# A four-block vision tower on one core: each feed-forward's last pair multiplied image by image into two PSUM banks of its own

## The chip, the cores and the metric

The kernel runs on one core of a Trainium2 chip. A core has five engines with an instruction stream each: TensorE (PE) for matmuls, VectorE (DVE), ScalarE (ACT), GpSimd (POOL), and SyncE (SP), which here issues DMAs. They meet only at semaphores. The metric is the device time of one execution in microseconds (us); lower is better. Three runs of the kernel before took 987.06, 989.70 and 989.99 us, median 989.7.

## The reference, cut to what matters

Input x is 32 images of 128 tokens by 192 features. Five blocks follow each other, each with a residual except the first:

```
h = conv over 7 tokens, 192x192 projection, layernorm, relu          (x)
h = h + causal self-attention with 12 heads, projected 2304 -> 192    (layernorm(h))
h = h + feed-forward 0 (class tokens go to gated experts)             (layernorm(h))
h = h + self-attention with 12 heads of 16                            (layernorm(h))
h = h + gelu(layernorm(h) @ W1 + b1) @ W2                             feed-forward 1
```

A feed-forward widens 192 features to 768, applies the exact gelu, and comes back to 192. In feed-forward 0 the first six tokens of each image take experts instead; the patch tokens take the same form as feed-forward 1, with a bias b2 after W2. All in float32.

## The kernel before, in words

The program has four phases: `mixing_phase` (the first two blocks), `feed_forward_phase` for feed-forward 0, `attention_phase`, and `feed_forward_phase` for feed-forward 1. Each phase is a `Block`: every engine's stream for the phase is written out in Python order, and at the block's end all five engines meet at a barrier (L892 in the profile) before any of them goes on to the next phase. So a phase lasts as long as its latest engine. `h` stays in SBUF as [128 tokens, 32 images, 192 features] throughout.

`feed_forward_phase(nc, io, keep, n)` is called twice; `first` is true for feed-forward 0. It walks over 16 pairs u of two images (256 tokens, `T2`). The program's tile names carry the suffix `_f`. For a pair:

- DVE (`normalise`, `centre`) and POOL (`rstd_of`) normalise two images; PE (`transpose_x`, L1348) turns them; DVE (`split_x`) splits the result into a rounded high part and a remainder.
- PE (`hidden`, L1359 to L1363): 30 matmuls of 256 columns write the 768 hidden features into three PSUM banks `hid_ps[0..2]`.
- ACT (`gelu`, L1276 and L1281) takes the gelu out of each bank into `gf` and its rounded copy into `gh` (semaphore `g_hi`); DVE (`low_gelu`, L1110) makes the remainder `gl` (`g_lo`).
- PE (`project`, L1374 and L1380): 12 matmuls of `gh` against 384 columns (W2's high and low part side by side), six for each image, then 12 of `gl` against 192 columns, six for each image. They accumulate in `out_ps`, one bank for each image. Before the first one PE waits for `h_added >= u`, that is until the pair before has been taken out of the same two banks. After the last of the 24, `out_ready` goes up by one.
- DVE (`add_to_h`, L1117 and L1119): two additions of 128x384 elements (both images at once) from `out_ps` onto `h`: the left halves of the banks, then the right halves. The second raises `h_added`.
- In feed-forward 1, SP stores the pair (L1033, 192 KB) in a register loop, one DMA for each `h_added`, and waits for all 16 at the end. In feed-forward 0 nothing is stored to the output.

The work is software-pipelined by hand. In PE's step u stand `transpose_x(u + 2)`, `hidden(u + 1)` and `project(u)`. The last two steps have less: step 14 ends with `hidden(15)` and `project(14)`, step 15 has only `project(15)`. DVE's step u begins with `add_to_h(u - 1)`; the last pair's addition stands alone behind the loop. In feed-forward 0 the last DVE steps also hold work for the attention phase: `variance` (L1122 to L1126) and `centre_heads` (L1132) of its first images, and POOL follows with L1080. The banks `x_ps` (2), `hid_ps` (3), `out_ps` (2) and, in feed-forward 0, `cls_ps` (1) fill the eight PSUM banks.

Of the kernel before, what the change touches and what calls it, by code (L numbers as in the profile page):

```python
# [7 lines left out]
ALU = mybir.AluOpType  # L8
# [3 lines left out]
B, L, D = 32, 128, 192  # L12
# [4 lines left out]
PAIR = 2  # L17
NPAIR = B // PAIR
# [16 lines left out]
HJ = HID // 128  # L35
# [837 lines left out]
def store_class_tokens(sp, h, res, lo, hi, stored):  # L873

    for i in range(NCLS):
        q, t = i // 2, i % 2
        sp.dma_start(h[i:i + 1, lo:hi, :], res[B * q + lo:B * q + hi, t, :]).then_inc(stored, 16)


def feed_forward_phase(nc, io, keep, layer):  # L880
# [11 lines left out]
    with ExitStack() as ctx:  # L892
        def sb(name, shape, dt=F32):
            return ctx.enter_context(nc.sbuf_tensor(f"{name}_f{layer}", shape, dt))

        def psum(name, shape, dt=F32):
            return ctx.enter_context(nc.psum_tensor(f"{name}_f{layer}", shape, dt))

        def sem(name):
            return ctx.enter_context(nc.semaphore(f"{name}_f{layer}"))  # L900

        h, ident, nhalf = keep["h"], keep["ident"], keep["nhalf"]
        first = layer == 0
        T2 = PAIR * L

        raw1, raw2, b1, w1, w2 = keep["raw1"], keep["raw2"], keep["b1"], keep["w1"], keep["w2"]
# [4 lines left out]
        gh = [sb(f"gh{q}", [128, HJ, T2], F32R) for q in range(2)]  # L911
        gl = [sb(f"gl{q}", [128, HJ, T2], F32R) for q in range(2)]
# [23 lines left out]
        hid_ps = [psum(f"hid_ps{i}", [128, BANK]) for i in range(3)]  # L936
# [16 lines left out]
        gelu_ready = sem("gelu_ready")  # L953
        g_hi = sem("g_hi")
        g_lo = sem("g_lo")
        out_ready = sem("out_ready")
        half_added = sem("half_added")
        h_added = sem("h_added")
        stored = sem("stored")
        ATT_LOADS = 4  # L960
        cls = keep["cls"] if first else None
        if first:
            b2_added = sem("b2_added")
# [38 lines left out]
        @block.sync  # L1002
        def _(sp):
            if first:

                for i in range(NCLS):
                    q, t = i // 2, i % 2
                    sp.dma_start(cls["tok"][B * q:B * q + B, t, :], h[i:i + 1, :, :]).then_inc(tok_in, 16)
                sp.dma_start(cls["gw"][:], io["gw"].rearrange("(c p) n -> p c n", c=2)).then_inc(cls_in, 16)
                sp.dma_start(cls["a1b"][:], io["a1b"]).then_inc(cls_in, 16)  # L1010
                for e in range(NEXP):
                    sp.dma_start(cls["a1"][:, e], io["a1"][e].rearrange("(c p) f -> p c f", c=2)).then_inc(a1_in[e], 16)
                for e in range(NEXP):
                    sp.dma_start(cls["a2"][:, e], io["a2"][e].rearrange("(j p) d -> p j d", p=128)).then_inc(a2_in, 16)
                for t in range(2):
                    sp.dma_start(cls["b_high"][:, t, :], io["a2b"][3 + t:4 + t].to_broadcast([3 * B, D])).then_inc(cls_in, 16)
                for q in range(3):
                    sp.dma_start(cls["b_low"][B * q:B * q + B, :], io["a2b"][q:q + 1].to_broadcast([B, D])).then_inc(cls_in, 16)

                for key in ("wq", "wk", "wv", "wo"):  # L1020
                    sp.dma_start(att[key][:], io[f"att_{key}"]).then_inc(att_in, 16)
                sp.wait_ge(att_in, 16 * ATT_LOADS)
                sp.wait_ge(cls_in, 16 * 7)
                sp.wait_ge(a2_in, 16 * NEXP)
                sp.wait_ge(res_ready, 1)
                sp.wait_ge(h_added, BREAK)
                store_class_tokens(sp, h, res, 0, BREAK * PAIR, res_stored)
                sp.wait_ge(res_stored, 16 * NCLS)
            else:
                out_v = io["out"].rearrange("b l d -> l b d")  # L1030
                with sp.Fori(0, NPAIR) as u:
                    sp.wait_ge(h_added, u + 1)
                    sp.dma_start(out_v[:, bass.ds(u * PAIR, PAIR), :], h[:, bass.ds(u * PAIR, PAIR), :]).then_inc(stored, 16)  # L1033
                sp.wait_ge(stored, 16 * NPAIR)

        @block.gpsimd
        def _(pool):
# [46 lines left out]
        def _(dve):  # L1084
# [27 lines left out]
            def add_to_h(u):  # L1112
                if first:
                    dve.wait_ge(b2_added, u + 1)
                dve.wait_ge(out_ready, u + 1)
                hp = h[:, bass.ds(u * PAIR, PAIR), :] if not isinstance(u, int) else h[:, u * PAIR:u * PAIR + PAIR, :]
                nc.vector.tensor_tensor(hp, out_ps[:, :, 0:D], hp, ALU.add).then_inc(half_added, 1)  # L1117
                dve.wait_ge(half_added, u + 1)
                nc.vector.tensor_tensor(hp, out_ps[:, :, D:2 * D], hp, ALU.add).then_inc(h_added, 1)  # L1119

            def variance(k):
                nc.vector.bn_stats(a_stats[:], h[:, k, :])  # L1122
                dve.drain()
                nc.vector.bn_aggr(a_mv[:, k % 2], a_stats[:]).then_inc(aggr_step, 1)
                dve.wait_ge(aggr_step, k + 1)
                nc.vector.tensor_scalar(a_mv[:, k % 2, 1:2], a_mv[:, k % 2, 1:2], EPS_LN, None, ALU.add).then_inc(var_ready, 1)  # L1126
# [109 lines left out]
            for u in range(2, NPAIR):  # L1236
# [21 lines left out]
                if first and u == NPAIR - 1:  # L1258
                    centre_heads(2)
                    variance(3)  # L1260
            add_to_h(NPAIR - 1)

        @block.scalar
        def _(act):
# [74 lines left out]
        def _(pe):  # L1339
            def transpose_x(u, q):  # L1340
                if u >= NORMED:
                    pe.wait_ge(ends_ready, u + 1 - NORMED)
                if u > 1 + SPLIT:
                    pe.wait_ge(xs_lo_ready, u - 1 - SPLIT)
                for i in range(PAIR):
                    for c in range(2):
                        at = T2 * c + L * i
                        ins = nc.tensor.transpose(x_ps[q][:, at:at + L], xf[q][:, i, L * c:L * c + L], ident[:])  # L1348
                ins.then_inc(x_in_bank, 1)
# [17 lines left out]
            def project(u, q):  # L1367
                pe.wait_ge(g_hi, u * 3 + 3)
                if not (isinstance(u, int) and u == 0):
                    pe.wait_ge(h_added, u)  # L1370
                for i in range(PAIR):
                    t = slice(L * i, L * i + L)
                    for c in range(HJ):
                        nc.tensor.matmul(out_ps[:, i, 0:2 * D], gh[q][:, c, t], w2[:, c].rearrange("f s d -> f (s d)"),  # L1374
                                         start=(c == 0), stop=False, skip_group_check=True)
                pe.wait_ge(g_lo, u * 3 + 3)
                for i in range(PAIR):
                    t = slice(L * i, L * i + L)
                    for c in range(HJ):
                        ins = nc.tensor.matmul(out_ps[:, i, 0:D], gl[q][:, c, t], w2[:, c, 0, :], start=False,  # L1380
                                               stop=(c == HJ - 1), skip_group_check=True)
                ins.then_inc(out_ready, 1)

            def transpose_classes():
                pe.wait_ge(c_xf_ready, 2)
                for t in range(2):
                    for c in range(2):
                        at = (2 * c + t) * R
                        ins = nc.tensor.transpose(xt_ps[:, at:at + R], c_xf[:, t, DC * c:DC * c + DC], ident[0:R, 0:R])
                ins.then_inc(xt_in_bank, 1)  # L1390
# [55 lines left out]
            def step(u, q, ahead2, ahead1):  # L1446
                if ahead2:
                    transpose_x(u + 2, q)
                if ahead1:
                    hidden(u + 1, 1 - q)  # L1450
                unit = 2 * (u - UNIT0)
                if first and 0 <= unit < 2 * NEXP:
                    class_hidden(unit)
                project(u, q)
                if first and u == UNIT0 - 2:
                    transpose_classes()
                if first and u == UNIT0 - 1:
                    class_logits()
                if first and 0 <= unit < 2 * NEXP:
                    class_hidden(unit + 1)  # L1460
                if first and u == LOW_AT:
                    class_low()
                if first and u == HIGH_AT:
                    class_high()
                if first and u == FOLD_AT:
                    fold_scores()
                if first and u == FOLD_AT + 1:
                    fold_outputs()
# [549 lines left out]
```

## Time and profile before

| | before |
|---|---|
| time, median of 3 runs (range) | 989.7 us (987.06 to 989.99) |
| the profiled execution's own time | 986.65 us |
| its span, first to last instruction | 984.8 us |
| mean granted TensorE clock | 0.99 |
| PE busy, with 9194 matmuls | 935.9 us (95%) |
| DVE busy | 744.6 us (76%) |
| ACT busy | 587.9 us (60%) |
| POOL busy | 355.1 us (36%) |

The table is the profile's first part. The busy share is an average over the whole span; PE's slices show 9 or full nearly everywhere, with the first slices, the start of each phase and the last slice lower. Times in the rows are counted from the span's start. In the timeline a row gives start, duration, engine, line, operation, tiles and count; the bracket is the idle time of the engine before it and what ended it. PE and PEld are the matmuls and the weight loads beside them. A matmul's duration includes the way of its last column out to PSUM, so consecutive matmuls overlap in the rows, and a group of rows ends later than PE is free for the next.

### The profile page before, as it was taken

What the parts mean: (1) busy time and instruction counts of PE and PEld (TensorE: products, weight loads), DVE (VectorE), ACT (ScalarE), POOL (GpSimd) and SP (SyncE); (2) the same over time, 40 slices, a digit from 0 to 9 for tenths busy, and PEclk for the clock granted to TensorE, in tenths of its full rate; (3) what the DMA queues carried; (4) which work ended last, traced back from release to release, by engine and by line L of the source; (5) the groups of instructions that cost most, each with busy time, mean ns of one, the idle gap of its engine ahead of it and who ended that gap; (6) DMA issues with size and microseconds to landing.
All of it is one profiled execution on the core that took longest, in us unless ns stands there. A gap on an engine that the chain in (4) does not pass through costs nothing. (4 is left out here: it accounts for less than half of the span.)

```text
span 984.8 us, 23877 instructions
## 1 busy us (share of the span) xinstructions
PE 935.9 (95%) x9194; PEld 828.6 (84%) x9194; DVE 744.6 (76%) x2231; ACT 587.9 (60%) x1826; POOL 355.1 (36%) x279
## 2 busy tenths in 40 slices
PE   3889999999999999999999899997999999899997
PEld 2678888888888887888888899997888888699997
DVE  7887788888888877866846866564788888687874
ACT  2565775756756656576565466352666676575663
POOL 2356678667655443544623221231101121021110
PEclk9999999999999999999999999998999999999999
DMA  7658968977870000000004700001100000000101
GB/s 185 153 123 154 180 120 173 180 145 158 168 145 10 2 1 2 2 1 2 2 1 87 191 1 2 1 6 34 28 2 3 3 2 3 2 17 25 33 25 33
DMA packets 29131, 59.24 MB, mean 60 GB/s; under 512 B 3430, under 2 KB 20890, under 8 KB 28764
## 3 DMA queue, kind: packets, MB, share of 16 engines
q0 software_dynamic: 7056, 38.54, 19.8%
q1 hardware_dynamic: 21964, 19.18, 8.0%
q8 instruction: 74, 1.21, 0.5%
q14 instruction: 37, 0.30, 0.1%
HBM read 54.27 MB, written 3.15 MB: 58 GB/s over the span
## 5 line engine op out<-in xcount | busy, mean ns | idle before, releaser
L612 ACT ACTIVATE probs<-s_ps,nmax 128x128 f32<-128x128 f32 x384 | 141.5, 435 | 3.6 <-DVE nmax L411 3.4
L1276 ACT ACTIVATE gf_f<-hid_ps_f,b 128x256 f32<-128x256 f32 x192 | 79.7, 466 | 81.9 <-PE hid_ps_f L1363 80.6
L606 ACT ACTIVATE probs_t<-ring 128x512 f32<-128x512 f32 x96 | 50.4, 597 | 128.8 <-PE ring L760 128.8
L284 POOL TENSOR_TENSOR rstd<-mv,nhalf 128x1 f32<-128x1 f32 x32 | 59.9, 1871 | 159.9 <-DVE mv L373 159.9
L411 DVE CUSTOM_DVE_ANT_0 s_ps<-s_ps,mask 128x128 f32<-128x128 f32 x384 | 99.0, 320 | 14.7 <-PE s_ps L734 13.6
L298 POOL TENSOR_TENSOR probs<-probs,rinv 128x1536 f32<-128x1536 f32 x32 | 91.6, 2863 | 45.6 <-DVE rinv L419 45.6
L612 ACT ACTIVATION_READ_ACCUMULATOR probs<-s_ps,nmax 128x1 f32 x384 | 105.6, 275 | 0.0
L357 DVE SCALAR_TENSOR_TENSOR conv<-x_pad,taps,conv 96x512 f32<-96x512 f32 (+1 forms) x108 | 102.0, 965 | 1.8 <-ACT conv L628 1.8
L1040 POOL TENSOR_TENSOR rstd_f<-mv_f,nhalf 128x2 f32<-128x2 f32 x28 | 28.4, 1013 | 192.6 <-DVE mv_f L1092 192.6
L620 ACT ACTIVATE g<-ring 128x512 f32<-128x512 f32 (+1 forms) x160 | 93.0, 609 | 1.6 <-PE ring L774 1.6
L1110 DVE TENSOR_TENSOR gl_f<-gf_f,gh_f 128x512 fp32r<-128x512 f32 x96 | 66.7, 701 | 36.0 <-ACT gh_f L1281 34.8
L1716 ACT ACTIVATE probs_t_a<-bank_a 128x384 f32<-128x384 f32 x128 | 55.6, 490 | 54.0 <-PE bank_a L1769 54.0
L1614 DVE TENSOR_REDUCE nmax_a<-bank_a 128x3 f32<-128x384 f32 x128 | 62.4, 552 | 22.5 <-PE bank_a L1754 22.5
L1374 PE MATMUL out_ps_f<-w,gh_f 128*128 128x384 f32 x384 | 73.2, 339 | 3.8 <-DVE h L1119 3.1
L783 PE MATMUL o_ps<-g,probs_t 128*64 128x192 f32 x768 | 69.5, 330 | 0.0
L1374 PEld LDWEIGHTS out_ps_f<-w,gh_f 128*128 128x128 f32 x384 | 65.8, 188 | 4.2 <-issue 3.4
L734 PE MATMUL s_ps<-ys,xt 128*64 128x256 f32 (+1 forms) x768 | 68.6, 327 | 0.2 <-issue 0.2
L779 PE MATMUL o_ps<-g,probs_t 128*128 128x192 f32 x384 | 67.6, 326 | 1.0 <-ACT probs_t L606 1.0
L770 PE MATMUL ring<-w,xs_hi 128*128 128x512 f32 (+1 forms) x160 | 63.1, 395 | 2.8 <-DVE w L563 1.4
L292 POOL TENSOR_TENSOR ys_half<-xt,wqk 128x1024 f32<-128x1024 f32 x32 | 61.2, 1912 | 12.1 <-ACT xt L598 12.1
L734 PEld LDWEIGHTS s_ps<-ys,xt 128*64 128x64 f32 x768 | 51.1, 138 | 15.9 <-issue 1.4
L783 PEld LDWEIGHTS o_ps<-g,probs_t 128*64 128x64 f32 x768 | 52.3, 137 | 13.2 <-issue 7.2
(222 smaller groups left out, 2586.0 us busy)
## 6 DMA issues: line engine op xcount, KB each, us to landing
wte_acc<-in_wte POOLq DMA_DIRECT2D x49, 768.0 KB, 10.4
cls_a<-in_a SPq DMA_DIRECT2D x10, 576.0 KB, 10.9
out<-h SPq DMA_DIRECT2D x16, 192.0 KB, 2.0
x_pad<-in_x SPq DMA_DIRECT2D x2, 768.0 KB, 16.2
g<-in_w_o SPq DMA_DIRECT2D x1, 1152.0 KB, 6.3
g<-in_w_o SPq DMA_DIRECT2D x2, 576.0 KB, 9.7
raw<-in_ffn_w SPq DMA_DIRECT2D x2, 576.0 KB, 5.9
x_pad<-in_x SPq DMA_DIRECT2D x4, 192.0 KB, 6.8
```

The costliest lines, as they stand in the source:

```text
L298: nc.gpsimd.tensor_tensor(probs[:, q], probs[:, q], rinv[:, q, :, None].to_broadcast([L, H, L]), ALU.mult).then_inc(probs_ready, 1)
L357: nc.vector.scalar_tensor_tensor(dst, x_pad[:, c, slots, t:t + L], taps[:, c, t:t + 1], dst, ALU.mult, ALU.add).then_inc(conv_step, 1)
L411: ins = nc.vector.tensor_tensor_reduce(head, head, mask[:, i // 2, :], 1.0, 3e38, ALU.add, ALU.min, nmax[:, q, HG * j + i:HG * j + i + 1])
L612: ins = nc.scalar.activation(probs[:, q, i, :], s_ps[:, j, L * (i % HG):L * (i % HG) + L], ACT.Exp, bias=nmax[:, q, i:i + 1], scale=-1.0, ...
L620: nc.scalar.activation(g[q][:, lo:hi], ring[G_BANK[j]][:, 0:hi - lo], ACT.Copy).then_inc(bank_free[G_BANK[j]], 1)
L734: return nc.tensor.matmul(dst[:, lo:lo + 2, 0:keys], x[:, queries], y[:, lo:lo + 2, 0:keys], start=start, stop=not start, skip_group_check ...
L770: nc.tensor.matmul(dst, xs_hi[q][:, 0, :], w3[:, HI, lo:hi], start=True, stop=False)
L779: nc.tensor.matmul(o_ps[:, 0:D], probs_t[:, j, :], g[q][:, D * j:D * j + D], start=(j == 0), stop=False, skip_group_check=True)
L783: ins = nc.tensor.matmul(o_ps[rows, 0:D], probs_t[:, j, queries], g[q][:, D * j:D * j + D], start=False, stop=(j == H - 1), skip_group_che ...
L1110: nc.vector.tensor_tensor(gl[q][:, c], gf[:, c], f32(gh[q][:, c]), ALU.subtract).then_inc(g_lo, 1)
L1276: ins = nc.scalar.activation(gf[:, c, :], hid_ps[i][:, T2 * (c % 2):T2 * (c % 2) + T2], ACT.Gelu, bias=b1[:, c:c + 1])
L1374: nc.tensor.matmul(out_ps[:, i, 0:2 * D], gh[q][:, c, t], w2[:, c].rearrange("f s d -> f (s d)"), start=(c == 0), stop=False, skip_group_c ...
```

## The change

The last pair of each feed-forward (u = 15) gets a projection of its own, `project_last`. It writes image 0 into `hid_ps[0]` and image 1 into `hid_ps[1]` instead of `out_ps`. It waits for `gelu_ready` and `g_hi` of the pair, and no longer for `h_added`. The order is by image: six `gh` and six `gl` matmuls for image 0, then six and six for image 1, with `out_ready` raised after each image. DVE adds each image by itself (`add_last`: two additions of 128x192). SP's loop in feed-forward 1 runs over 15 pairs; the last pair is stored by two DMAs of 96 KB, each behind its image's `h_added`, written without registers. Both feed-forwards take the change, the stores only the second.

```diff
--- before.py
+++ after.py
@@ -1028,10 +1028,13 @@
                 sp.wait_ge(res_stored, 16 * NCLS)
             else:
                 out_v = io["out"].rearrange("b l d -> l b d")
-                with sp.Fori(0, NPAIR) as u:
+                with sp.Fori(0, NPAIR - 1) as u:
                     sp.wait_ge(h_added, u + 1)
                     sp.dma_start(out_v[:, bass.ds(u * PAIR, PAIR), :], h[:, bass.ds(u * PAIR, PAIR), :]).then_inc(stored, 16)
-                sp.wait_ge(stored, 16 * NPAIR)
+                for i in range(PAIR):
+                    sp.wait_ge(h_added, NPAIR + i)
+                    sp.dma_start(out_v[:, B - PAIR + i, :], h[:, B - PAIR + i, :]).then_inc(stored, 16)
+                sp.wait_ge(stored, 16 * (NPAIR - 1 + PAIR))
 
         @block.gpsimd
         def _(pool):
@@ -1117,6 +1120,15 @@
                 nc.vector.tensor_tensor(hp, out_ps[:, :, 0:D], hp, ALU.add).then_inc(half_added, 1)
                 dve.wait_ge(half_added, u + 1)
                 nc.vector.tensor_tensor(hp, out_ps[:, :, D:2 * D], hp, ALU.add).then_inc(h_added, 1)
+
+            def add_last(i):
+                if first:
+                    dve.wait_ge(b2_added, NPAIR)
+                dve.wait_ge(out_ready, NPAIR + i)
+                hi = h[:, B - PAIR + i, :]
+                nc.vector.tensor_tensor(hi, hid_ps[i][:, 0:D], hi, ALU.add).then_inc(half_added, 1)
+                dve.wait_ge(half_added, NPAIR + i)
+                nc.vector.tensor_tensor(hi, hid_ps[i][:, D:2 * D], hi, ALU.add).then_inc(h_added, 1)
 
             def variance(k):
                 nc.vector.bn_stats(a_stats[:], h[:, k, :])
@@ -1258,7 +1270,8 @@
                 if first and u == NPAIR - 1:
                     centre_heads(2)
                     variance(3)
-            add_to_h(NPAIR - 1)
+            for i in range(PAIR):
+                add_last(i)
 
         @block.scalar
         def _(act):
@@ -1381,6 +1394,21 @@
                                                stop=(c == HJ - 1), skip_group_check=True)
                 ins.then_inc(out_ready, 1)
 
+            def project_last(u, q):
+                pe.wait_ge(gelu_ready, u * 3 + 3)
+                pe.wait_ge(g_hi, u * 3 + 3)
+                for i in range(PAIR):
+                    t = slice(L * i, L * i + L)
+                    for c in range(HJ):
+                        nc.tensor.matmul(hid_ps[i][:, 0:2 * D], gh[q][:, c, t], w2[:, c].rearrange("f s d -> f (s d)"),
+                                         start=(c == 0), stop=False, skip_group_check=True)
+                    if i == 0:
+                        pe.wait_ge(g_lo, u * 3 + 3)
+                    for c in range(HJ):
+                        ins = nc.tensor.matmul(hid_ps[i][:, 0:D], gl[q][:, c, t], w2[:, c, 0, :], start=False,
+                                               stop=(c == HJ - 1), skip_group_check=True)
+                    ins.then_inc(out_ready, 1)
+
             def transpose_classes():
                 pe.wait_ge(c_xf_ready, 2)
                 for t in range(2):
@@ -1451,7 +1479,10 @@
                 unit = 2 * (u - UNIT0)
                 if first and 0 <= unit < 2 * NEXP:
                     class_hidden(unit)
-                project(u, q)
+                if u < NPAIR - 1:
+                    project(u, q)
+                else:
+                    project_last(u, q)
                 if first and u == UNIT0 - 2:
                     transpose_classes()
                 if first and u == UNIT0 - 1:
```

PE's stream at the end of feed-forward 1, before (`out_ps_f` is the two-bank accumulator, `w` here is W2; the first two rows are the end of pair 14's projection):

```order
L1380 MATMUL out_ps_f<-w,gl_f 128x192 [waits g_lo_f1]
L1380 MATMUL out_ps_f<-w,gl_f 128x192 x11
L1374 MATMUL out_ps_f<-w,gh_f 128x384 [waits h_added_f1,g_hi_f1]
L1374 MATMUL out_ps_f<-w,gh_f 128x384 x11
L892 UNCONDITIONAL_BRANCH
```

The same place now, from the last rows of pair 14's projection on (L1393 is before's L1380):

```order
L1393 MATMUL out_ps_f<-w,gl_f 128x192 x11
L1403 MATMUL hid_ps_f<-w,gh_f 128x384 [waits g_hi_f1,gelu_ready_f1]
L1403 MATMUL hid_ps_f<-w,gh_f 128x384 x5
L1408 MATMUL hid_ps_f<-w,gl_f 128x192 [waits g_lo_f1]
L1408 MATMUL hid_ps_f<-w,gl_f 128x192 x5
L1403 MATMUL hid_ps_f<-w,gh_f 128x384 x6
L1408 MATMUL hid_ps_f<-w,gl_f 128x192 x6
L892 UNCONDITIONAL_BRANCH
```

The wait for `h_added_f1` is gone from the last pair, the 24 matmuls are the same in number and size, and they stand in two halves. Feed-forward 0 has the same rows with `_f0`.

DVE's stream at the end of feed-forward 0, before (from the last step's attention work on):

```order
L1132 TENSOR_SCALAR xp_a<-h,mv_a,rstd_a 128x12x16 [waits rstd_ready_a,set_up_f0]
L1122 BN_STATS stats_a<-h 128x6
L1124 BN_AGGR mv_a<-stats_a 128x2
L1126 TENSOR_SCALAR mv_a<-mv_a 128x1 [waits aggr_step_a]
L1117 TENSOR_TENSOR h<-out_ps_f,h 128x384 [waits out_ready_f0,b2_added_f0]
L1119 TENSOR_TENSOR h<-out_ps_f,h 128x384 [waits half_added_f0]
L892 UNCONDITIONAL_BRANCH
```

The same place now (L1144 and L1134 to L1138 are before's L1132 and L1122 to L1126):

```order
L1144 TENSOR_SCALAR xp_a<-h,mv_a,rstd_a 128x12x16 [waits rstd_ready_a,set_up_f0]
L1134 BN_STATS stats_a<-h 128x6
L1136 BN_AGGR mv_a<-stats_a 128x2
L1138 TENSOR_SCALAR mv_a<-mv_a 128x1 [waits aggr_step_a]
L1129 TENSOR_TENSOR h<-hid_ps_f,h 128x192 [waits out_ready_f0,b2_added_f0]
L1131 TENSOR_TENSOR h<-hid_ps_f,h 128x192 [waits half_added_f0]
L1129 TENSOR_TENSOR h<-hid_ps_f,h 128x192 [waits out_ready_f0,b2_added_f0]
L1131 TENSOR_TENSOR h<-hid_ps_f,h 128x192 [waits half_added_f0]
L892 UNCONDITIONAL_BRANCH
```

Two additions of 384 columns became four of 192, two for each image; what stands ahead of them did not move.

## Rows read from the trace of the kernel before

**Rows 1.** Timeline, end of feed-forward 1 (pair 14 at 972.44, pair 15 at 977.37).

```profile
973.92 0.63 ACT L1281 ACTIVATE gh_f<-gf_f 128x512 fp32r<-128x512 f32 x1
...
974.56 1.48 PE L1380 MATMUL out_ps_f<-w,gl_f 128*128 128x192 f32 x12
974.59 0.69 DVE L1110 TENSOR_TENSOR gl_f<-gf_f,gh_f 128x512 fp32r<-128x512 f32 x1 [0.70 <-ACT gh_f L1281]
...
976.67 0.56 DVE L1119 TENSOR_TENSOR h<-out_ps_f,h 128x384 f32<-128x384 f32 x1
...
977.37 2.35 PE L1374 MATMUL out_ps_f<-w,gh_f 128*128 128x384 f32 x12 [1.33 <-DVE h L1119]
...
979.56 1.48 PE L1380 MATMUL out_ps_f<-w,gl_f 128*128 128x192 f32 x12
981.08 0.56 DVE L1117 TENSOR_TENSOR h<-out_ps_f,h 128x384 f32<-128x384 f32 x1 [3.85 <-PE out_ps_f L1380]
981.67 0.56 DVE L1119 TENSOR_TENSOR h<-out_ps_f,h 128x384 f32<-128x384 f32 x1
```

**Rows 2.** Timeline, the last store of SP.

```profile
982.44 0.38 SPq L1033 DMA_DIRECT2D out<-h  x1
```

**Rows 3.** Timeline, end of feed-forward 0 and first matmul of attention.

```profile
671.59 1.48 PE L1380 MATMUL out_ps_f<-w,gl_f 128*128 128x192 f32 x12
...
674.13 0.56 DVE L1119 TENSOR_TENSOR h<-out_ps_f,h 128x384 f32<-128x384 f32 x1
...
674.83 2.33 PE L1374 MATMUL out_ps_f<-w,gh_f 128*128 128x384 f32 x12 [1.77 <-DVE h L1119]
...
675.53 0.15 DVE L1126 TENSOR_SCALAR mv_a<-mv_a 128x1 f32<-128x1 f32 x1
...
677.00 1.48 PE L1380 MATMUL out_ps_f<-w,gl_f 128*128 128x192 f32 x12
...
679.18 0.56 DVE L1119 TENSOR_TENSOR h<-out_ps_f,h 128x384 f32<-128x384 f32 x1
...
680.06 0.52 PE L1791 MATMUL bank_a<-ident,xp_a 128*128 128x128 f32 x3 [1.58 <-PEq L892]
```

**Rows 4.** Chain that ended last, 960 to 985: start, time until the next piece, what.

```profile
965.60 2.11 PE out_ps_f L1374 x12
967.71 1.32 PE out_ps_f L1380 x12
...
977.37 2.35 PE out_ps_f L1374 x12
```

**Rows 5.** Instructions of L1619 (attention's addition onto h): min/median/max ns.

```profile
L1619 DVE TENSOR_TENSOR h<-bank_a,h x32: 347/358/359, 709.6 to 859.9; 128x192 f32<-128x192 f32 x32
```

**Rows 6.** Instructions of L1033 on SP's queue, min/median/max ns.

```profile
L1033 SPq FUSED_REGOPS  x16: 74/74/89, 874.9 to 982.3; - x16
L1033 SPq MOVE out<-h x16: 29/29/38, 875.0 to 982.4; - x16
...
DMA to landing us min/median/max: 2.0/2.0/2.0
```

**Rows 7.** Windows, last store: busy by engine, clock granted, DMA share, GB/s.

```profile
983.60:983.80 0.20, 0.00 (x0) 0.00 (x0) 0.00 (x0) 0.00 (x0) 0.00 (x0) 1.00 1.04 326
```

**Rows 8.** Windows of 1 us at attention's start: busy PE, PEld, DVE, ACT, POOL, clock.

```profile
680.00:681.00 1.00, 0.52 (x3) 0.31 (x3) 0.00 (x0) 0.39 (x1) 0.00 (x0) 1.00 0.00 0
681.00:682.00 1.00, 0.75 (x4) 0.78 (x5) 0.00 (x0) 0.10 (x1) 0.00 (x0) 0.62 0.10 23
...
691.00:692.00 1.00, 1.00 (x31) 0.88 (x24) 0.70 (x2) 0.00 (x0) 0.00 (x0) 0.76 0.80 221
```

**Rows 9.** Timeline of PE, attention's scores of three images.

```profile
689.57 1.66 PE L1754 MATMUL bank_a<-kt_a,qt_a 32*128 32x128 f32 x24
...
699.49 0.95 PE L1754 MATMUL bank_a<-kt_a,qt_a 32*128 32x128 f32 x24 [0.49 <-DVE on_a L1637]
...
704.31 0.95 PE L1754 MATMUL bank_a<-kt_a,qt_a 32*128 32x128 f32 x24 [0.28 <-DVE on_a L1637]
```

## The prediction

> **What bounds the kernel now.** I read the page first. PE is busy for 95% of the span, and the chain that ended last consists of PE pieces nearly throughout. So time can be won in two ways: PE has less to do, or it stands still less. The change leaves all matmuls as they are, so I looked for its idle time around the two last pairs, in the timeline. At the end of feed-forward 1 PE finishes pair 14 and then stands still for 1.33 us until the second of DVE's additions is done; the releaser in the bracket is DVE L1119 [rows 1]. After pair 15's last matmul come two additions on an otherwise idle chip, SP's register work, the issue of the last store at 982.44 [rows 2] and its landing. At the end of feed-forward 0 the same wait is 1.77 us long, and the attention phase's first matmul, at 680.06, follows the last addition (679.18 + 0.56 = 679.74) by 0.32 us [rows 3]. These are two places where all engines wait for one chain. What is shortened there shortens the whole run, unless something else is late there.
>
> **Removed: PE's wait for the banks.** What ends it now is `h_added`. What could be late next are the gelu parts of pair 15. `gh` is complete at 973.92 + 0.63 = 974.55 and `gl` at 974.59 + 0.69 = 975.28 [rows 1]; the added wait for `gelu_ready` is older than `gh`, since ACT makes `gh` from it. When could PE go on? In the undisturbed stream the chain gives 2.11 us for twelve `gh` matmuls and 1.32 us for twelve `gl` ones until the next work starts [rows 4]. Pair 14's `gl` group starts at 974.56, so pair 15 can start at 975.88 instead of 977.37: 1.49 us earlier, with `gh` 1.33 us and `gl` 0.60 us ready before that. In feed-forward 0 it is 671.59 + 1.32 = 672.91 instead of 674.83: 1.92 us [rows 3].
>
> **The matmuls by image.** Before, the last pair takes 2.19 us from its first `gh` to its first `gl` matmul in feed-forward 1 (977.37 to 979.56) and 2.17 us in feed-forward 0 [rows 1, 3]; a pair that follows other matmuls takes 2.11 us [rows 4]. The restart costs 0.08 and 0.06 us, and goes. The split adds one change more from `gl` to `gh` matmuls in mid-stream. No row shows this change alone; 2.11 us for twelve of 384 columns straight behind other matmuls shows nothing lost at the start of a group. I take 0, with 0 to 0.1 us each as the bound, the upper end from the restart. In feed-forward 1 the last result is then there at 975.88 + 2.11 + 1.48 = 979.47, and DVE starts 0.04 us later as before (981.08 against 979.56 + 1.48 = 981.04 [rows 1]), at 979.51. In feed-forward 0 it is 672.91 + 3.59 = 676.50, and with the 0.11 us of before (679.18 less one addition of 0.59 is 678.59, against 678.48) 676.61.
>
> **The additions.** Image 0 has its results after half the stream, 1.72 us, and 0.16 us of way out: at 977.76 in feed-forward 1, where DVE has been free since about 977.23 (976.67 + 0.56). Its two additions fit into the 1.75 us until image 1. In feed-forward 0 DVE still has attention work until 675.53 + 0.15 = 675.68 [rows 3]; image 0's additions take until 676.4, before the 676.61 at which image 1 is ready. The margin is only 0.2 us, but a miss costs no more than it is missed by. What is left on the path is image 1: two additions of 128x192. The same operation of this shape, bank plus `h`, takes 347 to 359 ns in the attention phase, beside a busy PE [rows 5]; of 128x384 it takes 560 ns [rows 1]. Two times 0.20 us is 0.40 us less in each phase. In feed-forward 1 `h` is complete at 979.51 + 0.74 = 980.25 instead of 982.23, in feed-forward 0 at 677.35 instead of 679.74. No other engine takes its place there: POOL's last work hangs on DVE's at 675.68, and ACT ends earlier.
>
> **The stores.** The last two DMAs have no register work ahead: 74 + 29 ns, 0.10 us [rows 6]. The last one moves 96 KB instead of 192 KB. At the 326 GB/s of the window [rows 7] 196,608 bytes take 0.60 us, half of them 0.30 us; the rest of the 2.0 us to landing is fixed. I take 0.30 us, bounds 0 (the landing does not move) and 0.30. Image 0's store is issued at about 978.7, after pair 14's (ready since 977.23, landed 2.0 us later), and has 1.6 us before the last one needs the queue; SP takes 0.38 us for an issue [rows 2]. So one issue more is covered; without cover it would cost that 0.38 us.
> The rows speak of a landing of 2.0 us at 192 KB. The Trainium skill ("DMA: Bandwidth & Descriptors", Rules for kernel authors) says to coalesce small transfers, and that splitting one over disjoint halves brings nothing, as both run on the same engines; its fit in "Anatomy of one DMA" has a fixed part of about 2 us and bytes over 436 GB/s. By that fit, an estimate, the last store would save 0.23 us instead of 0.30, and two stores one behind the other would lose. Here the first leaves while PE is still multiplying, so the rule does not bite as long as they are 1.6 us apart.
>
> **Sum.** Feed-forward 0: 1.92 + 0.06 + 0.40 = 2.38, by the end times 679.74 - 677.35 = 2.39. Feed-forward 1: 982.23 - 980.25 = 1.98, plus 0.10 and 0.30: 2.38. Together 4.8 us; with the bounds 4.2 to 4.8. Against the profiled execution, 986.65 us, that gives 981.9. But that execution was quicker than all three timed runs, by 3.0 us against their median. The four times of before lie in two groups, 987 and 990, and have a mean of 988.35. I put the forecast in the middle: 988.35 - 4.8 = 983.6 us. The spread of before is half as large as the gain, so the likeliest case's own range is 981 to 986.
>
> **The rivals.**
> *Only one end counts* (10%). The attention phase may start earlier and give it back, if its first images hang on something that did not move. For it: its first 10 us are not full. Against it: its first matmul follows the barrier, POOL's work for it is ready, and SP's loads of that phase are issued behind the same barrier, so they move along. Left is 2.4 us: 986.0.
> *The clock stays up* (12%). The granted clock falls to half in the window 681 to 682 and is back in 691 to 692 [rows 8]. Ahead of it PE stood still for 1.77 us, then for 1.58 us and then only worked in pieces [rows 3]. The first of these gaps goes. If that were enough, attention's first groups would run at full rate: the scores take 1.66 us at half and 0.95 us at full clock [rows 9]. The stretch at half clock lasts some 10 us; were PE alone on the path in it, full clock would save 5 us, but PE also waits for ACT and DVE there (0.75 us busy in the window from 681). I take 3 us as an estimate: 980.6. Against it: the second gap and the thin work behind it stay.
> The Trainium skill ("TensorE: Matmul & The Clock Gate", Part 1) has the clock throttled by default and released by activity; by that, a fuller stretch ahead speaks for this case and against the next.
> *The clock stays down longer* (5%, the case on the other side). The place is the same. An image of attention takes 704.31 - 699.49 = 4.82 us at full clock with PE full; at half it would take up to twice that. One image more at half clock costs up to 4.8 us and eats the whole gain: 988.4. Slower by over 0.3% it becomes from 1.6 images on, two would give 993. For it speaks only that the work shifts by 2.4 us against whatever sets the clock.
> *Nothing is gained* (5%): PE starts pair 15 no earlier because the gelu side, not the banks, holds it, or image order makes PE stall between the halves. The 0.60 us by which `gl` is early speak against: 988.4.
>
> **How the numbers follow.** Forecast 68%, one end 10%, clock up 12%, clock down 5%, nothing 5%. The range 980.3 to 987.3 takes in the forecast with its spread, the one-end case and nearly all of the clock-up case. A difference of 0.3%, 3.0 us, is about what a measurement of this kernel can tell. The forecast's 4.8 us lies beyond it, but with a spread of 3 us between runs some 7% of it would read as no change. Faster: 0.63 + 0.03 + 0.12 = 0.78. No change: 0.05 from the forecast, 0.07 from one end, 0.02 and 0.04 from the last two: 0.18. Slower: 0.04.
>
> **What would show it.** Right: pair 15's first matmul in both phases without a bracket, some 1.3 us after the start of pair 14's `gl` group; two additions of 0.36 us each behind the last matmul; the attention phase's first matmul near 677.7; the last store issued near 980.4; a span near 980. Wrong: a bracket ahead of pair 15's matmuls or between its halves; a landing of 2.0 us still; a half clock over a longer or shorter stretch than 681 to 691; or a start of attention that is earlier while its fifth image is not.

## The result, and the profile after

The changed kernel takes 980.2 us (median of 4, 979.06 to 981.01) beside 989.04 us of the kernel before (median of 4, 987.06 to 989.99); ratio 0.9914, 95% interval 0.9894 to 0.9934. It is faster, by 8.8 us between these medians, where 4.8 us had been worked out. The measured time lies 0.1 us under the lower end of the stated range. Later runs, many of them, bring the gain down to 6.7 us. At equal granted clock 5.0 us of it are left, beside the 4.8 us worked out; the rest goes with the clock.

The profiled executions are 986.65 us (span 984.8) and 981.01 us (span 979.2), 5.6 us apart. Timeline of the changed kernel, end of feed-forward 0; it answers to [rows 3]:

```profile
670.90 1.48 PE L1393 MATMUL out_ps_f<-w,gl_f 128*128 128x192 f32 x12
...
672.22 1.23 PE L1403 MATMUL hid_ps_f<-w,gh_f 128*128 128x384 f32 x6
...
673.28 0.81 PE L1408 MATMUL hid_ps_f<-w,gl_f 128*128 128x192 f32 x6
...
673.93 1.24 PE L1403 MATMUL hid_ps_f<-w,gh_f 128*128 128x384 f32 x6
...
674.92 0.36 DVE L1129 TENSOR_TENSOR h<-hid_ps_f,h 128x192 f32<-128x192 f32 x1
675.01 0.81 PE L1408 MATMUL hid_ps_f<-w,gl_f 128*128 128x192 f32 x6
...
675.92 0.36 DVE L1129 TENSOR_TENSOR h<-hid_ps_f,h 128x192 f32<-128x192 f32 x1 [0.26 <-PE hid_ps_f L1408]
676.32 0.36 DVE L1131 TENSOR_TENSOR h<-hid_ps_f,h 128x192 f32<-128x192 f32 x1
...
676.99 0.52 PE L1822 MATMUL bank_a<-ident,xp_a 128*128 128x128 f32 x3 [1.18 <-PEq L892]
```

No row of pair 15's matmuls has a bracket: PE goes from pair 14 to image 0 and on to image 1 without standing still. Pair 15 starts 1.32 us after the start of pair 14's `gl` group. DVE is free 0.26 us before image 1's results, so image 0's additions are just covered (predicted: 0.2 us). From the start of pair 14's `gl` group to attention's first matmul it was 680.06 - 671.59 = 8.47 us and is 6.09 us: 2.38 us less, the predicted 2.38.

The same view, end of feed-forward 1, answering to [rows 1, 2]:

```profile
971.43 1.48 PE L1393 MATMUL out_ps_f<-w,gl_f 128*128 128x192 f32 x12
...
972.75 1.24 PE L1403 MATMUL hid_ps_f<-w,gh_f 128*128 128x384 f32 x6
...
975.46 2.09 SPq L1036 DMA_DIRECT2D out<-h  x2
975.56 0.81 PE L1408 MATMUL hid_ps_f<-w,gl_f 128*128 128x192 f32 x6
976.40 0.36 DVE L1129 TENSOR_TENSOR h<-hid_ps_f,h 128x192 f32<-128x192 f32 x1 [0.97 <-PE hid_ps_f L1408]
976.79 0.36 DVE L1131 TENSOR_TENSOR h<-hid_ps_f,h 128x192 f32<-128x192 f32 x1
```

And the instructions of L1036, the two new stores:

```profile
L1036 SPq DMA_DIRECT2D out<-h x2: 368/368/369, 975.5 to 977.2; - x2
...
DMA to landing us min/median/max: 1.6/1.6/1.7
```

From the start of pair 14's `gl` group to the span's end it was 984.8 - 974.56 = 10.24 us and is 979.2 - 971.43 = 7.77 us: 2.47 us less, predicted 2.38. The two stores land 1.6 to 1.7 us after their issue instead of 2.0 us [rows 6]. Between these two ends nothing moved: attention's first matmul to pair 14's `gl` group of feed-forward 1 takes 294.50 us before and 294.44 us after. What is left of the 5.6 us is 0.69 us ahead of feed-forward 0's end (671.59 and 670.90), in code that is the same in both. There one row differs; the same window of 5 us in before and then in after (columns: us, busy PE, PEld, DVE, ACT, POOL, granted clock, DMA share, GB/s):

```profile
550.00:555.00 5.00, 4.92 (x30) 4.92 (x31) 3.73 (x9) 1.60 (x4) 0.00 (x0) 0.66 1.10 326
```

```profile
550.00:555.00 5.00, 5.00 (x42) 5.00 (x43) 4.11 (x10) 2.74 (x7) 0.00 (x0) 1.00 1.10 327
```

In the same 5 us the profiled execution of before has a granted clock of 0.66 and gets 30 matmuls through, that of after has 1.00 and gets 42. PE stands still for 2.5 us ahead of that place in both, so whether the clock falls there differs from execution to execution of the same code. That is the first sign of where the rest of the 8.8 us may be.

### The profile page after: what moved, and what is told of

Read it like the earlier page. It is cut to its first block and busy times, and to the rows that moved or that the text cites. A ratio compares the mean times of both kernels' runs of the same rounds, so it can differ in the third digit from the quotient of the medians.

```text
span 979.2 us, 23878 instructions
## 1 busy us (share of the span) xinstructions
PE 932.7 (95%) x9194; PEld 825.9 (84%) x9194; DVE 745.1 (76%) x2235; ACT 587.2 (60%) x1826; POOL 356.4 (36%) x279
## 5 line engine op out<-in xcount | busy, mean ns | idle before, releaser
L1387 PE MATMUL out_ps_f<-w,gh_f 128*128 128x384 f32 x360 | 68.5, 339 | 0.6 <-ACT gh_f L1294 0.6
L779 PEld LDWEIGHTS o_ps<-g,probs_t 128*128 128x128 f32 x384 | 61.8, 189 | 1.2 <-issue 1.2
```

Source lines behind the costliest of these rows:

```text
L779: nc.tensor.matmul(o_ps[:, 0:D], probs_t[:, j, :], g[q][:, D * j:D * j + D], start=(j == 0), stop=False, skip_group_check=True)
```

## The experiments

Every execution comes with the mean granted clock of its span. That turned out to be the key, so the runs are read together here. The kernel before was executed 80 times beside the experiments: 982.1 to 990.1 us, mean 987.2, standard deviation 1.8. Its time follows its clock: in the first 63 of them, the 12 at a mean clock of 0.986 have a mean of 989.8 us, the 13 at 0.991 one of 985.6. A fit over the 179 executions of the table below, with one slope and one level for each kernel, gives 0.69 us for each 0.001 of mean clock and leaves 0.6 us unexplained in one execution. So each kernel has two numbers: its mean difference from before, and its difference at equal clock, which the fit knows to 0.2 us (standard error; 0.3 us for kernels with six executions). The last column is the prediction's path sum for the part of the change that it has.

| kernel | executions | mean us | mean clock | from before | at equal clock | by the path |
|---|---|---|---|---|---|---|
| before | 80 | 987.2 | 0.9895 | | | |
| changed (three sets) | 16 | 980.6 | 0.9919 | -6.7 | -5.0 | -4.8 |
| feed-forward 0 only (two sets) | 18 | 983.6 | 0.9909 | -3.6 | -2.7 | -2.4 |
| feed-forward 1 only | 12 | 985.0 | 0.9888 | -2.2 | -2.8 | -2.4 |
| banks only | 11 | 982.2 | 0.9905 | -5.0 | -4.3 | -3.5 |
| order only | 12 | 985.9 | 0.9897 | -1.3 | -1.2 | -1.2 |
| one last store | 6 | 979.9 | 0.9938 | -7.3 | -4.3 | -4.4 |
| before, wait filled | 12 | 985.4 | 0.9923 | -1.9 | +0.1 | 0 |
| changed, filled | 6 | 978.3 | 0.9957 | -9.0 | -4.7 | -4.8 |
| changed, filled more | 6 | 978.2 | 0.9958 | -9.0 | -4.6 | -4.8 |

The profiled execution of each kernel gives the three pieces of the run that matter: A from the start of pair 14's `gl` group to attention's first matmul, B from there to the `gl` group of pair 14 in feed-forward 1, C from there to the end. "Fell" says whether the clock fell between pair 14 and the barrier, or in attention's first 12 us.

| profiled execution | A | B | C | fell before the barrier | fell at attention's start |
|---|---|---|---|---|---|
| before | 8.47 | 294.50 | 10.24 | no | yes |
| before, second | 10.05 | 294.36 | 10.30 | yes | yes |
| feed-forward 1 only | 10.05 | 294.52 | 7.81 | yes | yes |
| order only | 9.65 | 294.52 | 9.32 | yes | yes |
| before, wait filled | 8.39 | 292.56 | 10.26 | no | no |
| changed | 6.09 | 294.44 | 7.77 | no | yes |
| changed, second | 6.09 | 294.51 | 7.75 | no | yes |
| changed, third | 6.10 | 294.49 | 7.79 | no | yes |
| feed-forward 0 only | 6.10 | 294.52 | 10.25 | no | yes |
| feed-forward 0 only, second | 6.09 | 292.70 | 10.25 | no | no |
| banks only | 6.48 | 292.74 | 8.73 | no | no |
| one last store | 6.09 | 294.36 | 8.15 | no | yes |
| changed, filled | 6.28 | 291.17 | 7.81 | no | no |
| changed, filled more | 6.28 | 292.65 | 7.78 | no | no |

### The changed kernel again, the kernel before against itself

No edit. Of the changed kernel:

> The changed kernel once more, in more rounds. In the two profiled executions the rows at the two ends account for 4.85 us (2.38 and 2.47) of the 5.6 us between the spans; the timed runs showed 8.8 us between the medians. Path theory: the change is worth 4.8 us, and the rest is how many stretches of half clock an execution happens to catch; over more runs the difference comes down to 4 to 6 us. Rival (the change also removes something in the unprofiled runs, a stretch of half clock at attention's start above all): it stays at 8 us or more.

Measured: 979.84 against 987.04 us, ratio 0.9933 (0.9910 to 0.9957), 6.6 us by the ratio. It lies between the two theories. Of the kernel before:

> The kernel before, timed against itself: 0 us between the two, with their spread. It shows how far apart the runs of one kernel lie here, and its profile is a second sample of the stretches of half clock; path theory expects executions of 986 to 990 us whose clock differs with their time.

Measured: 986.91 against 987.74 us, ratio 0.9989 (0.9976 to 1.0002): 0.8 us between the medians of equal kernels with 12 and 23 executions. A difference below 1 us between two sets means nothing here. Its profile brought the discovery. Pair 15 of feed-forward 0 in it:

```profile
671.29 1.48 PE L1380 MATMUL out_ps_f<-w,gl_f 128*128 128x192 f32 x12
...
674.53 3.47 PE L1374 MATMUL out_ps_f<-w,gh_f 128*128 128x384 f32 x12 [1.77 <-DVE h L1119]
...
677.80 1.96 PE L1380 MATMUL out_ps_f<-w,gl_f 128*128 128x192 f32 x12
...
681.34 0.52 PE L1791 MATMUL bank_a<-ident,xp_a 128*128 128x128 f32 x3 [1.58 <-PEq L892]
```

The same kernel's windows there:

```profile
674.00:675.00 1.00, 0.47 (x3) 0.50 (x4) 0.94 (x3) 0.00 (x0) 0.00 (x0) 1.00 0.00 0
675.00:676.00 1.00, 1.00 (x6) 1.00 (x5) 0.34 (x2) 0.00 (x0) 0.53 (x1) 0.69 0.00 0
676.00:677.00 1.00, 1.00 (x5) 1.00 (x4) 0.00 (x0) 0.00 (x0) 0.02 (x1) 0.50 0.00 0
```

The wait is the 1.77 us of [rows 3]. But here the clock falls to half, 1.2 GHz, within a microsecond of PE's restart at 674.53, and the twelve `gh` matmuls take 3.47 us instead of 2.33. The stretch A is 1.58 us longer than in the first profile. The prediction was worked out from an execution in which this happened not to occur.

### The two halves

```diff
-                if u < NPAIR - 1:
+                if u < NPAIR - 1 or not first:      # feed-forward 0 only; "or first" for feed-forward 1 only
                     project(u, q)
...
```

DVE's additions and, in the first case, SP's loop follow suit.

> The change in feed-forward 0 alone. Path theory: 2.4 us less than before, all of it between the start of pair 15 and attention's first matmul, and passed on unchanged to the end. Clock rival: 5 us or more, since only here does the change stand ahead of the stretch at half clock.

> The change in feed-forward 1 alone, stores included. Path theory: 2.4 us less than before, as the rows of after show 2.47. Clock rival: also 2.4 us, so that the rest must come from the other half. If both halves come to 4 us or more, neither theory holds as it stands.

Measured: 983.54 and 985.48 us against 987.04, ratios 0.9975 (0.9958 to 0.9993) and 0.9979 (0.9961 to 0.9998), that is 2.5 and 2.1 us by the ratios. Both agree with 2.4 us within intervals of some 2 us to either side, and pieces A and C show them where they should be: A 6.10 and C 10.25 in the first, C 7.81 in the second. The second half keeps the wait in feed-forward 0, and there the clock fell again behind it (A 10.05).

### Banks only, order only, one store

Banks only lets the last pair accumulate in two of the `hid` banks (made one tensor of three banks for it) in the old order:

```diff
+                acc = out_ps if u < NPAIR - 1 else hid_all
+                if u == NPAIR - 1:
+                    pe.wait_ge(gelu_ready, u * 3 + 3)
-                if not (isinstance(u, int) and u == 0):
+                elif not (isinstance(u, int) and u == 0):
                     pe.wait_ge(h_added, u)
...
```

> Own banks for the last pair in both feed-forwards, but the old order (twelve and twelve), one out_ready, additions of 128x384 over both banks, one store of 192 KB. Path theory: only the wait of PE and its restart go, 1.98 + 1.57 = 3.5 us. Rival (the split by image carries the gain): 1 us or less.

Measured: 982.10 against 987.04 us, ratio 0.9951 (0.9936 to 0.9966), 4.8 us by the ratio. The pieces say 8.47 - 6.48 = 1.99 us and 10.24 - 8.73 = 1.51 us, 3.5 in all, as worked out; the timed runs show 1.3 us more than that. Order only is the changed kernel with `out_ps[:, i]` in the place of `hid_ps[i]` and the old wait:

```diff
-                pe.wait_ge(gelu_ready, u * 3 + 3)
                 pe.wait_ge(g_hi, u * 3 + 3)
+                pe.wait_ge(h_added, u)
...
```

> The order by image, the additions and the stores of the changed kernel, but in the old banks and behind the old wait for h_added. Path theory: the wait of 1.3 and 1.8 us is back and 0.40 + 0.40 us of additions and 0.45 us of store remain as gain, 1.25 us in all, about no change by a single comparison. Rival (the split carries the gain): 3.5 us or more.

Measured: 986.55 against 987.74 us, ratio 0.9977 (0.9962 to 0.9992), 2.3 us by the ratio and 1.2 between the medians. Its end, in its timeline:

```profile
978.89 1.29 PE L1403 MATMUL out_ps_f<-w,gh_f 128*128 128x384 f32 x6 [1.33 <-DVE h L1122]
...
982.60 0.36 DVE L1129 TENSOR_TENSOR h<-out_ps_f,h 128x192 f32<-128x192 f32 x1 [0.98 <-PE out_ps_f L1408]
```

The wait of 1.33 us is back, the short additions stay: C is 9.32, 0.92 us less than before. With the 1.51 of the banks that is 2.43, beside the 2.47 of the changed kernel: the parts add up. Three quarters of the gain at the ends come from the banks. The last of the three:

```diff
-                for i in range(PAIR):
-                    sp.wait_ge(h_added, NPAIR + i)
-                    sp.dma_start(out_v[:, B - PAIR + i, :], h[:, B - PAIR + i, :]).then_inc(stored, 16)
+                sp.wait_ge(h_added, NPAIR + 1)
+                sp.dma_start(out_v[:, B - PAIR:B, :], h[:, B - PAIR:B, :]).then_inc(stored, 16)
...
```

> The changed kernel with one store of 192 KB for the last pair, issued after image 1. Path theory: the landing is 2.0 us again instead of 1.6 to 1.7, 0.35 us more than the changed kernel, too little for the timed runs; the rows must show it. Rival (the fixed part decides and small stores bring nothing): the landing stays at 1.7 us.

Measured: 979.56 against 987.74 us, ratio 0.9912 (0.9893 to 0.9932). C is 8.15 instead of 7.77, so the split of the store is worth 0.38 us; in time it can't be told from the changed kernel (980.6 with a standard error of 0.4, and 979.9 with 0.6). Its store of 192 KB, by the instructions of L1035:

```profile
L1035 SPq DMA_DIRECT2D out<-h x1: 396/396/396, 978.4 to 978.4; - x1
...
DMA to landing us min/median/max: 2.0/2.0/2.0
```

It lands 2.0 us after its issue, as before, where 96 KB take 1.6 to 1.7.

### Is it the wait that brings the clock down?

The kernel before, with its wait kept, but PE busy in it. The nine matmuls write into a bank that nobody reads any more.

```diff
                 pe.wait_ge(g_hi, u * 3 + 3)
+                if first and u == NPAIR - 1:
+                    pe.wait_ge(gelu_ready, u * 3 + 3)
+                    for _ in range(9):
+                        nc.tensor.matmul(hid_ps[2][:, 0:2 * D], gh[q][:, 0, 0:128], w2[:, 0].rearrange("f s d -> f (s d)"),
+                                         start=True, stop=True)
```

> The kernel before with nine matmuls of 384 columns in PE's wait ahead of feed-forward 0's last pair, whose results nobody reads; the wait itself stays. In three of the four traces so far that keep this wait (a second one of before, order only, second half only) the clock falls to half 1 to 2 us behind it, and pair 14's gl group to attention's first matmul takes 9.65 to 10.05 us instead of 8.47; in none of the six without it. Clock-by-wait theory: standing still costs twice, so here the stretch takes 8.5 us with the clock at full until attention starts, and the kernel is 1 us quicker than before on average. Rival (the falls there are chance, the wait has no part in them): nothing gained, and a fall there in most executions.

Measured: 985.19 against 987.38 us, ratio 0.9984 (0.9966 to 1.0002), which alone doesn't tell 1 us from 0. Against all 80 executions of before its mean is 1.9 us lower with a standard error of 0.75, and at equal clock it is the same (+0.1 with 0.2): what it gains goes with the clock. Its timeline:

```profile
669.19 1.48 PE L1385 MATMUL out_ps_f<-w,gl_f 128*128 128x192 f32 x12
...
670.50 1.75 PE L1372 MATMUL hid_ps_f<-w,gh_f 128*128 128x384 f32 x9
...
672.33 2.35 PE L1379 MATMUL out_ps_f<-w,gh_f 128*128 128x384 f32 x12
...
677.58 0.52 PE L1796 MATMUL bank_a<-ident,xp_a 128*128 128x128 f32 x3 [1.58 <-PEq L892]
```

Pair 15 waits as long as before but runs at full clock (2.35 us), A is 8.39. Over all traces: where PE stands still for 1.75 to 1.77 us ahead of pair 15, the clock fell behind it in three of four; where it does not, without the wait or with it filled, in none of ten. By chance alone (3 falls among 14) all three would be in those four in about 1 case of 90; but the pattern was first noticed in ten of these fourteen, and the four new ones all lack the standstill.

The timed executions say the same with more weight: the 104 of kernels in which PE stands still there (before, feed-forward 1 only, order only) have a mean clock of 0.9894, the 63 of kernels without the wait or with it filled, and with no other fillers, one of 0.9917. The difference, 0.0022 before rounding, has a standard error of 0.0004 and is worth 1.5 us by the fit.

The Trainium skill ("TensorE: Matmul & The Clock Gate", Part 1) calls the throttled state the default, released by activity; the traces fit that, with 1.2 GHz behind a standstill of 1.77 us in three of four. So the removed wait cost its own length and, in three of these four traces, 1.6 us more behind it. By these counts that is 1.2 us on the mean. The mean clock of a whole execution can't tell this place from attention's start, where the clock also stayed up in three of the eight traces of kernels without the standstill and without other fillers (feed-forward 0 only, second; banks only; before, wait filled) and in none of the four with it; so how the 1.5 us divide between the two places is not shown.

### The changed kernel twice more, one half again

> The changed kernel a third time, for its spread. Theory now: 4.85 us by the rows at equal clock, 1.2 us more because pair 15 of feed-forward 0 no longer runs at half clock in most executions: 6 us below before, 5 to 7.5. Rival (only the 4.85 us are real, the rest was luck of the draw): 4 to 5 us.

> The change in feed-forward 0 alone, a second time. Theory now: 2.4 us at equal clock and 1.2 us from the clock, 3.6 us below before; no fall of the clock between pair 14 and the barrier in the trace. Rival (only the rows' 2.4 us): 2 to 3 us.

Measured: 981.43 and 983.32 against 987.38 us, ratios 0.9936 (0.9921 to 0.9951) and 0.9956 (0.9942 to 0.9971), 6.3 and 4.3 us by the ratios. The second interval, 2.9 to 5.7 us, leaves out the 2.4 us of the rows alone. With the earlier sets the changed kernel is 6.7 us below before (standard error 0.4) and its first half 3.6 us (0.4): the 4.85 and 2.4 us of the rows, and 1.8 and 1.2 us that go with the clock. The first half shows A 6.09 once more.

### A quicker version

The changed kernel with six unread matmuls behind feed-forward 0's last pair and eleven in the waits of attention's first steps. The six are written into `hid_ps[2]`, which nobody reads any more, the eleven into a bank that attention does not use yet:

```diff
+            def fill(n):
+                for _ in range(n):
+                    nc.tensor.matmul(bank[:, 2 * ROWS - 1, 0:2 * D], w2[:, 0, 0, 0:128], w2[:, 0].rearrange("f s d -> f (s d)"),
+                                     start=True, stop=True)
...
+                if t == FIRST:
+                    fill(3)
                 if 0 <= t + 2 < B:
                     project_q(t + 2, scored)
```

In the same way `fill(2)` stands ahead of and `fill(6)` behind `scores(0)`.

> The changed kernel with 17 more matmuls of 384 columns whose results nobody reads: six behind feed-forward 0's last pair, eleven in the waits of attention's first steps. If thin work of PE there is what brings the half clock between 678 and 688.5, the clock stays at full and up to 3 us go on top of the change. If the clock falls all the same, the fillers cost up to 1 us, or 17 x 0.32 us = 5.4 us in the worst case, where all run at half clock on the path.

Measured: 978.50 against 987.74 us, ratio 0.9897 (0.9874 to 0.9920). The filled more version puts twelve more ahead of `transpose_classes`:

> The filled kernel with twelve more unread matmuls of 384 columns in PE's wait of 2.5 us for the class tokens near 548. If that wait brings the half clock seen at 550 to 554 in several traces, it goes, with 0.6 us in such executions: as the filled kernel or up to 0.5 us quicker, and attention's start once more at full clock. Rival (fillers do not set the clock): a stretch at half clock at 550 or at attention's start in spite of them.

Measured: 978.28 against 987.38 us, ratio 0.9908 (0.9893 to 0.9923). Together they have a mean of 978.2 us (12 executions, standard error 0.45), 2.3 us below the changed kernel (standard error 0.6) and 9.0 us below before; at equal clock they are no quicker than the changed kernel. Attention's start in the changed kernel, by windows:

```profile
679.00:684.00 5.00, 3.23 (x32) 2.67 (x31) 1.35 (x3) 0.98 (x2) 0.00 (x0) 0.50 0.28 75
684.00:689.00 5.00, 4.94 (x60) 4.40 (x59) 2.81 (x9) 2.27 (x3) 0.55 (x1) 0.57 0.89 210
```

And in the filled one:

```profile
679.00:684.00 5.00, 4.33 (x47) 3.61 (x47) 0.70 (x2) 1.47 (x3) 0.00 (x0) 1.00 0.04 9
684.00:689.00 5.00, 4.22 (x66) 3.24 (x64) 4.22 (x12) 3.16 (x6) 0.55 (x1) 1.00 0.73 172
```

Clock 1.00 instead of 0.50 and 0.57, and B 291.17 instead of 294.44 us: 3.3 us, the size of the "clock stays up" rival. The price is A, 6.28 instead of 6.09. The filled more version has twelve more matmuls ahead of 550 us. The clock stayed up there, but it did so in the trace of the first filled version too, without them. Near attention's end it fell, and B is 292.65. What the twelve add can't be told from these runs:

```profile
550.00:555.00 5.00, 4.96 (x42) 4.96 (x43) 4.12 (x10) 2.69 (x6) 0.00 (x0) 1.00 1.11 327
850.00:855.00 5.00, 3.38 (x17) 2.62 (x17) 3.33 (x11) 1.66 (x2) 0.00 (x0) 0.86 0.00 2
```

## Why the prediction was right, and where it was not

- **The removed wait.** 1.49 and 1.92 us with the restart of 0.08 and 0.06: right. Pair 15 starts 1.32 us after pair 14's `gl` group in both phases, no bracket is left, and banks only measured 1.51 and 1.99 us.
- **The split.** The price of a change from `gl` to `gh` in mid-stream was put at 0, and is: image 1 starts 1.71 and 1.73 us behind image 0, and half of the 3.43 us in [rows 4] is 1.72.
- **The additions.** 0.40 us each: right. 0.36 us each (358 ns) as in [rows 5]. A went from 6.48 (banks only) to 6.09 with them.
- **The stores.** 0.30 and 0.10 us: the split of the store is worth 0.38 us, the landing is 1.6 to 1.7 us. The register work is gone too. The fit that the prediction quotes from the Trainium skill ("DMA: Bandwidth & Descriptors") is one for DMAs issued by GpSimd, and its rule against splitting speaks of partition halves, where this split is by image. By that fit 192 KB would land in 2.45 us, an estimate; SP's store took 2.0 us, and halving it saved 0.3 to 0.4 us, not 0.23.
- **The sum.** 2.38 + 2.38 was predicted, 2.38 + 2.47 stands in the two profiles, and 5.0 us (standard error 0.2) is the difference at equal clock over 16 and 80 executions.
- **One sign was worked out wrongly.** The last store was to be issued near 980.4. That time counts only feed-forward 1's gain and leaves out feed-forward 0's 2.38 us ahead of it, which the span "near 980" does count. It was issued at 977.2: 980.4 less 2.38 and less the 0.69 us of the earlier stretch is 977.3. The span was 979.2.
- **What was wrong: one term had the size 0.** The prediction listed the clock as a rival, but only at attention's start, with 12%. In the part on the removed wait it priced the standstill at its length. It missed that pair 15 behind this standstill can run at half clock, as it does in three of the four traces that have it. The profile read for it was the one where this did not happen. The term measures 1.6 us when it occurs, 1.2 us on the mean by these counts; the changed kernel gains 1.9 us beyond the worked-out 4.8 us, with a standard error of 0.4 us, 1.7 of it by its higher mean clock.
- **The starting point.** The forecast took 988.35 us, the mean of four executions, as before's level. Eighty have a mean of 987.2. And the median of 980.2 comes from four quick executions of a kernel whose mean is 980.6. Of the 8.8 us between the first medians, 2.1 us were the draw. The forecast of 983.6 was 3.4 us above the first median: 1.9 us by what the changed kernel gains beyond the 4.8, 1.1 by before's level, 0.4 by the four executions. All three pushed the same way, and the time came out 0.1 us below the range.
- **The rivals.** "Only one end counts" fell: B is the same to 0.1 us. "The clock stays up" at attention's start did not come about in the changed kernel's traces: it fell there in three of three. In kernels with the new banks in feed-forward 0 and no fillers it fell in five of seven, in kernels with the unfilled wait in four of four; whether the change makes the fall rarer stays open. "The clock stays down longer" did not show, nor did "nothing is gained".

Banks only gains 0.8 us more at equal clock than its pieces say. Its trace shows where most of that can come from. The mean clock also counts stretches without matmuls, and here the clock falls at 981.08, 2.4 us after PE's last matmul, and stays at half to the end of the span:

```profile
981.08:982.48 1.40, 0.00 (x0) 0.00 (x0) 0.00 (x0) 0.00 (x0) 0.00 (x0) 0.50 0.40 128
```

That costs no time, but it lowers the mean clock by 0.0007, which the fit takes for 0.5 us. In both traces of before the clock stays at 1.00 over this last stretch; in the three of the changed kernel its mean is 0.86 to 0.95 there, worth 0.1 to 0.3 us. So the column at equal clock overstates a gain by a few tenths of a microsecond in such executions. How often the others end like this is not known, and the rest stays open.

## What to carry to other kernels

At the end of a phase an accumulator bank often has an idle neighbour: giving the last unit banks of its own removes a wait that software pipelining can't hide, and splitting it lets half of the additions and the store run under the other half. Work out such an end from the start of the last undisturbed group to the barrier, piece by piece; the pieces here held to 0.1 us. Then look at the granted clock of more than one execution: a standstill of PE can cost its length and the half speed behind it, and two kernels are compared better at equal clock, or with a few unread matmuls in the wait to see what the clock alone is worth.

## What the runs showed of the hardware

A standstill of TensorE of 1.77 us was followed by a fall of the clock from 2.4 to 1.2 GHz in three of four traces, 0.9 to 1.2 us after the restart. A kernel of 987 us varies by 8 us from execution to execution, and 0.69 us for each 0.001 of mean clock explains it to 0.6 us; the falls sit at the same few places (near 30 to 45, 65, 365, 550, 675 to 690 and 855 us), and each execution has some of them. Matmuls that nobody reads bought 2.3 us (standard error 0.6), with a higher mean clock and no difference at equal clock. A store of 96 KB lands 1.6 to 1.7 us after its issue, one of 192 KB 2.0 us.
